# An attention kernel on one Trainium2 core: the run of weighted values at the beginning of the slot

## The chip, the cores and the metric

The kernel runs on one core of a Trainium2 chip. The metric is the device time of one execution in microseconds (us), as the median of several runs.

## What is computed

Cross-attention for 128 sequences of 128 queries and 128 keys, width 256, 16 heads of 16 features, with a causal mask, a projection of the output, a residual and a normalisation without weights:

```python
Q = relu(queries @ Wq + bq)
K = relu(keys @ Wk + bk)
V = relu(values @ Wv + bv)
scores = einsum('hbqd,hbkd->hbqk', Q_, K_) / d ** 0.5
scores = where(key_masks == 0.0, NEG, scores)
scores = where(tril == 0.0, NEG, scores)
attn = softmax(scores, axis=-1)
out = einsum('hbqk,hbkd->hbqd', attn, V_)
out = queries + relu(out @ Wo + bo)
return (out - mean(out)) / (std(out) + EPS)
```

All is float32. The kernel splits float32 operands into two or three parts of fewer bits, so that fast matmuls give the accuracy.

## The kernel before

The work is a hand-written software pipeline. Each engine has one program, a list of **slots** n = 0 to 151; in slot n each stage works on its own sequence, a fixed number of slots behind the first. Four sequences make a **group** (512 tokens), for which loads, splits and the filling of the stacks are done at once, so the slots with n mod 4 = r = 0, 1, 2, 3 differ. Within a slot there are four **chunks** c of four heads. Slots 24 to 119 are a loop over eight slots, the others are written out. The engines are tied by counting semaphores alone: `wait(engine, semaphore, value)` holds an engine's whole queue until the count is reached, and `then_inc` raises it when an instruction is done. So an instruction that waits also holds everything behind it on its engine.

What the engines do in slot n, in the order of their queues:

- **TensorE**, chunk by chunk: `scores_t` (sequence n-9, L493 and L496: scores with the keys on the partitions, shifted by the row maxima, into `st_bank`), `scores` (sequence n-7, L479 and L482, into `s_bank`, for the maxima), in chunks 0 and 1 half a projection of Q or K (`project_qk`, L443). In chunk 0 also the transpose of `shift_parts` (sequence n-8, L538) and then the **run of weighted values** `weighted_v` of sequence n-10 (L507, four calls of four matmuls, into `pv_bank`). In chunk 2 the output projection of sequence n-16 (L547 and L550, which in a slot with r=0 wait for `o_lo` of their group), in chunk 3 the projection of V of sequence n-2 (L455 and L458) and, at r=0, the key sums (L563).
- **ScalarE**: per chunk the exponential `probs<-st_bank` (L633), which waits for `scores_t` of its chunk and, since `probs` has one buffer a chunk, for the weighted values of the sequence before. After that of chunk 0 come, at r=0, `o_hi` (L639, the upper part of the normalised output `o_all` of a group), the evacuation `o_raw<-pv_bank` (L647) and, at r=1, a split of the context. The other chunks hold `v_aug` (L655), `proj` (L664), a split of x and the last step of the normalisation (L673).
- **VectorE**: the maxima `neg_max<-s_bank` per chunk (L733), after the fourth `shift_parts` (L740, L742), the copy of the transposed shift (L759), at r=0 `var_n` (L764) and `o_lo` (L787: `o_all` less `o_hi`, both in SBUF), residual and statistics (L721 to L727), and casts for the split of Q and K (`first_part` L704, `second_part` L708).
- **GpSimd**: the subtractions of these splits (L878, L884, L863, L867) and at r=3 the multiplication `o_all` by `recip_all` (L913, two instructions), which waits for DMAs.
- **SyncE** issues all DMAs from one queue: at r=1 seven DMAs of `fill_stack` into `stack_q` (L347, L350), which wait for `scores_t` of the slot before, then in each slot the DMA of `shift` into `stack_q` (L366), which waits for L759 and for which `scores_t` of the next slot waits, then loads, denominators and reciprocals.

The waits on which the steps below rest:

```python
# weighted_v (TensorE)
wait(pe, exp_done, s.chunks(NC * b + c + 1))
# the exponential (ScalarE)
wait(act, st_ready, s.chunks(NC * b + c + 1))
wait(act, pv_ready, s.chunks(NC * (b - 1) + c + 1))
# o_hi (ScalarE)
wait(act, mult_done, s.at(2 * (g + 1), 4))
# the transpose (TensorE)
wait(pe, parts_done, s.seqs(b + 1))
# fill_stack (SyncE)
wait(sp, st_ready, s.chunks(NC * G * (g - 1)), True)
```

Of the kernel before, what the change touches and what calls it, by code (L numbers as in the profile page):

```python
# [40 lines left out]
ACT = mybir.ActivationFunctionType  # L41
# [3 lines left out]
NB = 128  # L45
# [4 lines left out]
G = 4  # L50
NG = NB // G
GT = G * P
CH = 4
NC = NH // CH
# [18 lines left out]
LC = 9  # L73
# [34 lines left out]
def wait(eng, sem, value, alone=False):  # L108

    if not isinstance(value, int) or value > 0:  # L110
        eng.wait_ge(sem, value)
        if alone and not isinstance(value, int):
            eng.nop(nofuse=True)
# [12 lines left out]
def build(nc, xT, cT, x, wq, wk, wv, wo, bqk, bvo, mask_q, mask_k, wo_plain, out):  # L126
# [6 lines left out]
    with ExitStack() as ctx:  # L133
# [47 lines left out]
        o_raw = [sb(f"o_raw{j}", [P, NC, GT]) for j in range(2)]  # L181
# [31 lines left out]
        pv_bank = bank("pv_bank")  # L213
# [16 lines left out]
        den_in = sem("den_in")  # L230
        num_in = sem("num_in")
# [14 lines left out]
        pv_ready = sem("pv_ready")  # L246
# [7 lines left out]
        o_evac = sem("o_evac")  # L254
# [41 lines left out]
        def tok(b):  # L296

            return slice((b % G) * P, (b % G) * P + P)
# [125 lines left out]
        def _(pe):  # L424
# [74 lines left out]
            def weighted_v(s, b, c):  # L499

                wait(pe, exp_done, s.chunks(NC * b + c + 1))
                if c == 0:
                    wait(pe, o_evac, s.seqs(b))
                    if b % 2 == 0:
                        wait(pe, v_evac, s.at(b // 2 + 1, RING // 2))
                for j in range(CH):
                    mm = pe.matmul(pv_bank[2 * D * j:2 * D * (j + 1), c * P:(c + 1) * P],  # L507
                                   v_aug[:, b % RING, CH * c + j, :], probs[:, c, j * P:(j + 1) * P],
                                   start=True, stop=True)
                mm.then_inc(pv_ready, 1)  # L510
# [14 lines left out]
            def slot(s):  # L525
                n, r = s.n, s.n % G
                for c in range(NC):
                    if s.has(n - LC, NB):
                        scores_t(s, c)
                    if s.has(n - LB, NB):  # L530
# [3 lines left out]
                    b = n - LB - 1  # L534
# [5 lines left out]
                    b = n - LW  # L540
# [14 lines left out]
                    g = (n - 4) // G  # L555
# [8 lines left out]
                                               start=(t == 0), stop=(t == KT - 1))  # L564
                        mm.then_inc(ksum_ready, 1)

                    b = n - LC - 1
                    if c == 0 and s.has(b, NB):
                        for cc in range(NC):
                            weighted_v(s, b, cc)  # L570
                if n == FLAG_SLOT + 1:

                    pe.wait_ge(key_bias_done, 2 * NG)
# [28 lines left out]
        def _(act):  # L602
# [21 lines left out]
            def slot(s):  # L624
                n, r = s.n, s.n % G
                for c in range(NC):
                    b = n - LC
                    if s.has(b, NB):
                        if c == 0 and b % G == 0:
# [5 lines left out]
                    g = (n - 16) // G  # L635
                    if c == 0 and r == 0 and s.has(g, NG):
                        wait(act, mult_done, s.at(2 * (g + 1), 4))
                        wait(act, wo_ready, s.seqs(G * g))
                        act.activation(o_hi[:], o_all[:], ACT.Copy).then_inc(o_hi_done, 1)  # L639
                    b = n - LC - 1  # L640
                    if c == 0 and s.has(b, NB):
                        g = b // G
                        wait(act, pv_ready, s.chunks(NC * (b + 1)))
                        if b % G == 0:
                            wait(act, den_in, s.at(16 * (g - 1), 32))
                            wait(act, num_in, s.at(16 * CH * (g - 1), 32 * CH))
                        act.activation(o_raw[g % 2][:, :, tok(b)], pv_bank[:].rearrange("p (c t) -> p c t", c=NC),  # L647
                                       ACT.Copy).then_inc(o_evac, 1)
                    if c == 0 and r == 1 and s.has(n // G, NG):
                        split_c(n // G, s)  # L650
                    b = n - 1 - LV
# [6 lines left out]
                    if c == 2 and s.has(n, NB):  # L658
                        g, t, tensor = n // G, r % 2, r // 2
# [6 lines left out]
                    g = n // G + 1  # L666
                    if c == 3 and r == 1 and s.has(g, NG):
                        split_x(g, s)
                    g = (n - 21) // G
# [295 lines left out]
```

## Time and profile before

| | |
|---|---|
| median of 3 runs | 1075.73 us (1075.58 to 1077.05) |
| profiled execution, its own time | 1074.03 us |
| its span, first to last instruction | 1072.3 us |
| TensorE matmuls busy | 901.0 us (84%) |
| VectorE busy | 770.5 us (72%) |
| ScalarE busy | 650.5 us (61%) |
| GpSimd busy | 598.0 us (56%) |
| mean granted TensorE clock | 0.972 of 2.4 GHz |
| 16 DMA engines, share of the span | 71.8% |

The span is shorter than the time by what lies before the first and behind the last instruction (1.7 us). In the rows PE is TensorE's matmuls, PEld its weight loads, DVE VectorE, ACT ScalarE, POOL GpSimd, SP SyncE and SPq its DMA queue. "a<-b" is a tile written and one read; "L507" is a line of the kernel. A bracket behind a row is idle time of the engine ahead of the instruction, and what ended it. Matmuls are pipelined, so the difference of two starts tells more than a duration.

### The profile page before, as it was taken

How to read it: one execution, taken by the hardware profiler on the slowest of the kernel's cores; microseconds unless marked ns; L12 is line 12 of the kernel's file. 1: busy time of each engine (PE TensorE's matmuls, PEld its weight loads, DVE VectorE, ACT ScalarE, POOL GpSimd, SP SyncE). 2: the span in 40 equal slices, each digit the busy share in tenths (PEclk: the TensorE clock that was granted, in tenths of full speed). 3: DMA queues.
4: the chain of work that ended last, by engine and by line, in shares of the span. 5: the costliest groups of instructions: out<-in, count | busy, mean ns of one | idle time of the engine just before them, and what ended most of it. 6: DMA issues, size and time to landing. Idle time of an engine off the chain costs nothing.

```text
span 1072.3 us, 34432 instructions
## 1 busy us (share of the span) xinstructions
PE 901.0 (84%) x12162; PEld 746.2 (70%) x12162; DVE 770.5 (72%) x1709; ACT 650.5 (61%) x1061; POOL 598.0 (56%) x432
## 2 busy tenths in 40 slices
PE   3479888888898899889898898988989998887752
PEld 2367677777777777777777777777777777776642
DVE  3156676777887777787877778878877778877742
ACT  2236646666666767666666666666667666655551
POOL 4454555565665655665665555656656556654111
PEclk9979999999999999999999999999999999999985
DMA  6765667777777787777777787777777887766542
GB/s 133 176 193 166 172 177 203 203 216 206 203 215 204 214 222 220 204 220 205 203 217 193 217 238 196 217 209 204 213 204 216 220 222 213 211 188 165 131 99 83
DMA packets 150686, 209.34 MB, mean 195 GB/s; under 512 B 33838, under 2 KB 68717, under 8 KB 150638
## 3 DMA queue, kind: packets, MB, share of 16 engines
q1 hardware_dynamic: 150638, 208.69, 71.8%
q8 instruction: 31, 0.51, 0.2%
q14 instruction: 17, 0.14, 0.0%
HBM read 68.19 MB, written 17.83 MB: 80 GB/s over the span
## 4 chain that ended last, share of the span: by engine, by line
PE 32%; DVE 20%; DMA 13%; issue 10%; SPq 6%; ACT 3%; DVEq 1%; POOL 1%; ACTq 0%; POOLq 0%
DMA stack_q<-shift 11%; PE qk_bank L443 7%; DVE neg_max L733 7%; PE pv_bank L507 6%; PE st_bank L493 5%; PE misc_bank L550 4%; PE s_bank L479 4%; ACT o_hi L639 3%; DVE shift_parts L742 3%; SPq L347 3%; DVE stats L725 2%; DVE z L721 2%; DVE shift_parts L740 2%; PE v_bank L458 2%; DVE o_lo L787 1%
## 5 line engine op out<-in xcount | busy, mean ns | idle before, releaser
L633 ACT ACTIVATE probs<-st_bank,key_bias 128x512 f32<-128x512 f32 x512 | 352.5, 690 | 337.8 <-PE pv_bank L507 306.1
L733 DVE TENSOR_REDUCE neg_max<-s_bank 128x4 f32<-128x512 f32 x512 | 345.4, 681 | 110.0 <-PE s_bank L482 108.6
L878 POOL TENSOR_TENSOR rest<-proj,part 128x512 f32<-128x512 f32 x128 | 170.7, 1354 | 149.7 <-DVE part L704 146.3
L493 PE MATMUL st_bank<-stack_q,stack_k 128*128 128x128 bf16 x2048 | 204.0, 222 | 58.8 <-DMA stack_q<-shift 58.5
L493 PEld LDWEIGHTS st_bank<-stack_q,stack_k 128*128 128x128 bf16 x2048 | 117.7, 98 | 134.2 <-DMA stack_q<-shift 65.4
L913 POOL TENSOR_TENSOR o_all<-o_all,recip_all 128x512 f32<-128x512 f32 x64 | 81.2, 1290 | 221.4 <-DMA recip_all<-recip_dram 221.4
L479 PE MATMUL s_bank<-stack_k,stack_q 128*128 128x128 bf16 x2048 | 199.8, 221 | 4.1 <-DMA stack_k<-part 3.1
L884 POOL TENSOR_TENSOR part<-rest,part 128x512 bf16<-128x512 f32 x128 | 158.9, 1261 | 56.2 <-DVE part L708 56.2
L479 PEld LDWEIGHTS s_bank<-stack_k,stack_q 128*128 128x128 bf16 x2048 | 142.1, 99 | 6.3 <-issue 4.7
L507 PE MATMUL pv_bank<-probs,v_aug 128*32 128x128 f32 x4096 | 143.7, 281 | 1.1 <-issue 0.2
L482 PE MATMUL s_bank<-tail_qk,id_bf 128*128 128x152 bf16 x512 | 118.1, 231 | 0.0
L496 PE MATMUL st_bank<-tail_kq,id_bf 128*128 128x152 bf16 x512 | 117.8, 230 | 0.0
L507 PEld LDWEIGHTS pv_bank<-probs,v_aug 128*32 128x32 f32 x4096 | 108.9, 112 | 5.3 <-issue 3.4
L664 ACT ACTIVATE proj<-qk_bank,bias_qk 128x512 f32<-128x512 f32 x128 | 89.1, 696 | 28.9 <-PE qk_bank L443 28.9
L863 POOL TENSOR_TENSOR xT_lo<-xT_raw,xT_hi 128x1024 fp32r<-128x1024 f32 x32 | 76.1, 2378 | 18.1 <-ACT xT_hi L611 11.8
L550 PE MATMUL misc_bank<-w_hi,o_hi 128*128 128x256 f32 x256 | 84.4, 330 | 0.0
L458 PE MATMUL v_bank<-w_hi,cT_hi 128*128 128x256 f32 x256 | 83.9, 328 | 0.0
L673 ACT ACTIVATE z<-z,neg_mean_rstd,rstd 128x256 f32<-128x256 f32 x128 | 77.2, 610 | 10.6 <-DVE neg_mean_rstd L773 10.6
L867 POOL TENSOR_TENSOR cT_lo<-cT_raw,cT_hi 128x1024 fp32r<-128x1024 f32 x32 | 76.3, 2386 | 9.8 <-ACT cT_hi L618 7.9
L647 ACT ACTIVATE o_raw<-pv_bank 128x512 f32<-128x512 f32 x128 | 76.0, 594 | 2.9 <-PE pv_bank L507 2.1
L443 PE MATMUL qk_bank<-xT_hi,w_hi 128*128 128x512 f32 x128 | 61.7, 482 | 16.8 <-POOL xT_lo L863 16.0
L443 PE MATMUL qk_bank<-cT_hi,w_hi 128*128 128x512 f32 x128 | 62.9, 491 | 15.4 <-ACT proj L664 11.8
(90 smaller groups left out, 1864.9 us busy)
## 6 DMA issues: line engine op xcount, KB each, us to landing
stack_q<-part SPq DMA_DIRECT2D x192, 256.0 KB
stack_k<-part SPq DMA_DIRECT2D x192, 256.0 KB, 4.1
xT_raw<-xT SPq DMA_DIRECT2D x32, 512.0 KB, 4.4
cT_raw<-cT SPq DMA_DIRECT2D x32, 512.0 KB, 4.5
x_rows<-x SPq DMA_DIRECT2D x32, 512.0 KB, 3.5
o_all<-o_raw SPq DMA_DIRECT2D x128, 128.0 KB, 4.0
recip_all<-recip_dram SPq DMA_DIRECT2D x128, 128.0 KB, 2.9
out<-z SPq DMA_DIRECT2D x32, 512.0 KB, 3.2
```

The costliest lines, as they stand in the source:

```text
L443: mm = pe.matmul(qk_bank[:], (w_hi, w_lo)[b][tensor][:, k, t * P:(t + 1) * P], src[a][:, k, :], start=(j == 0), stop=(j == 5))
L458: mm = pe.matmul(dst, src[a][:, k, tok(b)], (w_hi, w_lo)[c][2][:, k, :], start=False, stop=(j == 5))
L479: pe.matmul(s_bank[c % 2][:, (h % CH) * P:(h % CH + 1) * P], stack_q[g % 2][:, h, tok(b)], stack_k[g % 2][:, h, tok(b)], start=(h % CH == ...
L482: pe.matmul(tail(s_bank[c % 2]), id_bf[:], tail_qk[:].unsqueeze(1).to_broadcast([P, CH, NT]), start=False, stop=True).then_inc(s_ready, 1)
L493: pe.matmul(st_bank[c % 2][:, (h % CH) * P:(h % CH + 1) * P], stack_k[g % 2][:, h, tok(b)], stack_q[g % 2][:, h, tok(b)], start=(h % CH == ...
L496: pe.matmul(tail(st_bank[c % 2]), id_bf[:], tail_kq[:].unsqueeze(1).to_broadcast([P, CH, NT]), start=False, stop=True).then_inc(st_ready, 1)
L507: mm = pe.matmul(pv_bank[2 * D * j:2 * D * (j + 1), c * P:(c + 1) * P], v_aug[:, b % RING, CH * c + j, :], probs[:, c, j * P:(j + 1) * P], ...
L550: mm = pe.matmul(dst, (o_hi, o_lo)[a][:, k, tok(b)], (w_hi, w_lo)[m][3][:, k, :], start=False, stop=(j == 5))
L633: act.activation(probs[:, c, :], st_bank[c % 2][:], ACT.Exp, bias=key_bias[:, b % RING:b % RING + 1], scale=D ** -0.5).then_inc(exp_done, 1)
L733: dve.tensor_reduce(neg_max[:, b % 2, CH * c:CH * c + CH], s_bank[c % 2][:].rearrange("p (h k) -> p h k", k=P), AX.X, ALU.max, negate=True ...
L878: pool.tensor_tensor(rest[:, t, :], proj[tensor][:, t, :], parts[tensor][0][:, t, :], ALU.subtract).then_inc(rest_done, 1)
L884: pool.tensor_tensor(parts[tensor][2][:, t, :], rest[:, t, :], parts[tensor][1][:, t, :], ALU.subtract).then_inc(part3_done, 1)
```

## The change

The run of weighted values of sequence n-10 moves on TensorE from behind the first chunk's scores, half projection and transpose to the head of the slot. On ScalarE its evacuation `o_raw<-pv_bank` moves with it, ahead of the first exponential and of `o_hi`. Nothing is added or removed, and VectorE, GpSimd and SyncE keep their programs.

```diff
@@ TensorE, slot
                 for c in range(NC):
+                    b = n - LC - 1
+                    if c == 0 and s.has(b, NB):
+                        for cc in range(NC):
+                            weighted_v(s, b, cc)
                     if s.has(n - LC, NB):
                         scores_t(s, c)
...
                         mm.then_inc(ksum_ready, 1)
 
-                    b = n - LC - 1
-                    if c == 0 and s.has(b, NB):
-                        for cc in range(NC):
-                            weighted_v(s, b, cc)
@@ ScalarE, slot
                 for c in range(NC):
+                    b = n - LC - 1
+                    if c == 0 and s.has(b, NB):
+                        g = b // G
+                        wait(act, pv_ready, s.chunks(NC * (b + 1)))
+                        if b % G == 0:
+                            wait(act, den_in, s.at(16 * (g - 1), 32))
+                            wait(act, num_in, s.at(16 * CH * (g - 1), 32 * CH))
+                        act.activation(o_raw[g % 2][:, :, tok(b)], pv_bank[:].rearrange("p (c t) -> p c t", c=NC),
+                                       ACT.Copy).then_inc(o_evac, 1)
                     b = n - LC
                     if s.has(b, NB):
...
                         act.activation(o_hi[:], o_all[:], ACT.Copy).then_inc(o_hi_done, 1)
-                    b = n - LC - 1
-                    if c == 0 and s.has(b, NB):
-                        g = b // G
-                        wait(act, pv_ready, s.chunks(NC * (b + 1)))
...
```

What stands in TensorE's queue in chunk 0 of a slot before, from the end of the first scores to the first weighted values (the rows of L111 are registers and waits):

```order
L482 MATMUL s_bank<-tail_qk,id_bf 128x4x38
L111 ISA x2
L443 MATMUL qk_bank<-xT_hi,w_hi 128x512
L443 MATMUL qk_bank<-xT_hi,w_lo 128x512
L443 MATMUL qk_bank<-xT_lo,w_hi 128x512
L111 REGISTER_ALU x2
L538 MATMUL misc_bank<-id_bf,shift_parts 32x128
L111 REGISTER_ALU x2
L111 ISA
L507 MATMUL pv_bank<-probs,v_aug 32x128 x4
```

And with the change, in the same slot, where the transpose is L542:

```order
L443 MATMUL qk_bank<-xT_hi,w_hi 128x512
L443 MATMUL qk_bank<-xT_hi,w_lo 128x512
L443 MATMUL qk_bank<-xT_lo,w_hi 128x512
L111 REGISTER_ALU x2
L542 MATMUL misc_bank<-id_bf,shift_parts 32x128
L493 MATMUL st_bank<-stack_q,stack_k 128x128 x4
L496 MATMUL st_bank<-tail_kq,id_bf 128x4x38
```

The transpose is now followed by the scores of chunk 1; the run of L507 stands at the head of the slot.

ScalarE's queue around `o_hi`, before:

```order
L633 ACTIVATE probs<-st_bank,key_bias 128x512 [waits pv_ready,st_ready] x2
L639 ACTIVATE o_hi<-o_all 128x1024 [waits wo_ready,mult_done]
L647 ACTIVATE o_raw<-pv_bank 128x4x128 [waits pv_ready]
L633 ACTIVATE probs<-st_bank,key_bias 128x512 [waits pv_ready,st_ready]
L655 ACTIVATE v_aug<-v_bank 128x32x16 [waits pv_ready,v_ready]
```

And with the change, where the exponential is L642, `o_hi` L648 and the evacuation L634:

```order
L642 ACTIVATE probs<-st_bank,key_bias 128x512 [waits pv_ready,st_ready]
L634 ACTIVATE o_raw<-pv_bank 128x4x128 [waits pv_ready]
L642 ACTIVATE probs<-st_bank,key_bias 128x512 [waits pv_ready,st_ready]
L648 ACTIVATE o_hi<-o_all 128x1024 [waits wo_ready,mult_done]
L642 ACTIVATE probs<-st_bank,key_bias 128x512 [waits pv_ready,st_ready]
L655 ACTIVATE v_aug<-v_bank 128x32x16 [waits pv_ready,v_ready]
```

The evacuation has moved from behind `o_hi` to ahead of the first exponential of the slot.

## Rows read from the trace of the kernel before

**Rows 1.** Waits of TensorE and ScalarE, 200 to 1000 us: total us, times, longest us

```profile
ACT probs L633 <- PE pv_bank L507: 252.4, 106, 4.2
...
PE st_bank L493 <- DMA stack_q<-shift: 44.1, 31, 2.3
...
PE misc_bank L538 <- DVE shift_parts L742: 24.1, 25, 1.6
...
PE misc_bank L547 <- DVE o_lo L787: 14.2, 26, 2.3
```

**Rows 2.** Timeline of TensorE, slot r=0: start us, us, instructions, idle time ahead

```profile
521.65 0.23 PE L538 MATMUL misc_bank<-id_bf,shift_parts 128*32 128x128 bf16 x1 [0.96 <-DVE shift_parts L742]
...
521.90 1.08 PE L507 MATMUL pv_bank<-probs,v_aug 128*32 128x128 f32 x32
...
525.41 0.28 PE L547 MATMUL misc_bank<-bias_parts,ones_bf 128*128 128x256 bf16 x1 [0.41 <-DVE o_lo L787]
```

**Rows 3.** Timeline of VectorE, slots r=0 and r=1

```profile
520.33 1.19 DVE L742 TENSOR_TENSOR shift_parts<-neg_max,shift_parts 128x16 bf16<-128x16 f32 x1
...
524.11 1.23 DVE L787 TENSOR_TENSOR o_lo<-o_all,o_hi 128x1024 fp32r<-128x1024 f32 x1 [0.94 <-ACT o_hi L639]
...
531.40 0.20 DVE L759 COPY shift<-misc_bank 32x128 bf16<-32x128 bf16 x1
```

**Rows 4.** Timeline of SyncE's queue, end of slot r=0

```profile
526.79 3.84 SPq L347 DMA_DIRECT2D stack_q<-part  x6
```

**Rows 5.** Chain of waits, 519 to 537 us: start us, us, what

```profile
531.70 4.43 DMA stack_q<-shift
```

**Rows 6.** Timelines of GpSimd and ScalarE, slot r=0

```profile
518.98 2.51 POOL L913 TENSOR_TENSOR o_all<-o_all,recip_all 128x512 f32<-128x512 f32 x2 [5.50 <-DMA recip_all<-recip_dram]
...
521.45 2.82 POOL L884 TENSOR_TENSOR part<-rest,part 128x512 bf16<-128x512 f32 x2
...
523.03 1.05 ACT L639 ACTIVATE o_hi<-o_all 128x1024 fp32r<-128x1024 f32 x1
```

**Rows 7.** Timelines of four engines, the group at 215 us

```profile
215.09 2.98 POOL L913 TENSOR_TENSOR o_all<-o_all,recip_all 128x512 f32<-128x512 f32 x2 [7.16 <-DMA recip_all<-recip_dram]
...
218.03 2.28 POOL L884 TENSOR_TENSOR part<-rest,part 128x512 bf16<-128x512 f32 x2
...
218.18 1.06 ACT L639 ACTIVATE o_hi<-o_all 128x1024 fp32r<-128x1024 f32 x1 [0.86 <-POOL o_all L913]
...
219.27 2.12 DVE L787 TENSOR_TENSOR o_lo<-o_all,o_hi 128x1024 fp32r<-128x1024 f32 x1 [1.18 <-ACT o_hi L639]
...
221.45 0.28 PE L547 MATMUL misc_bank<-bias_parts,ones_bf 128*128 128x256 bf16 x1 [2.29 <-DVE o_lo L787]
```

**Rows 8.** Timelines of GpSimd and VectorE, the group at 640 us

```profile
640.13 2.52 POOL L913 TENSOR_TENSOR o_all<-o_all,recip_all 128x512 f32<-128x512 f32 x2 [5.00 <-DMA recip_all<-recip_dram]
...
646.75 1.21 DVE L787 TENSOR_TENSOR o_lo<-o_all,o_hi 128x1024 fp32r<-128x1024 f32 x1
```

**Rows 9.** Busy time by window: us, PE busy (x), PEclk, DMA share, GB/s

```profile
100.60:107.40 6.80, 4.79 (x58) 0.75 0.82 227
165.90:172.70 6.80, 4.70 (x58) 0.75 0.90 240
219.10:225.90 6.80, 4.51 (x67) 1.00 0.52 156
989.40:996.20 6.80, 4.50 (x81) 1.00 0.88 242
1002.00:1008.80 6.80, 4.41 (x64) 0.75 0.48 146
534.60:541.40 6.80, 5.25 (x78) 1.00 0.97 258
```

**Rows 10.** Chain of waits, 155 to 180 us, at either clock

```profile
170.47 1.71 PE pv_bank L507 x32
...
177.92 0.87 PE pv_bank L507 x32
```

More of the change, by code:

```diff
@@ L639, in slot @@
                         act.activation(o_hi[:], o_all[:], ACT.Copy).then_inc(o_hi_done, 1)
-                    b = n - LC - 1
-                    if c == 0 and s.has(b, NB):
-                        g = b // G
-                        wait(act, pv_ready, s.chunks(NC * (b + 1)))
[L644 to L648, printed above, removed]
                     if c == 0 and r == 1 and s.has(n // G, NG):
```

## The prediction

> **What bounds the kernel now.** I began with where TensorE (PE in the rows) stands idle in the steady stretch, 200 to 1000 us of the trace [rows 1]: 44.1 us for the DMA that brings `shift` into `stack_q`, 24.1 us for `shift_parts`, 14.2 us for `o_lo`; each comes once in a group of four sequences. The largest wait of all is ScalarE's (ACT), 252.4 us for the weighted values, but it costs nothing by itself. Then I read one group engine by engine. I count slots by r = n mod 4 and call the first score matmuls of a slot its start. On TensorE [rows 2], in slot r=0, the transpose waits 0.96 us for `shift_parts` and runs at 521.65, the run of weighted values follows at 521.90 and takes about 1.0 us, and the output projection waits 0.41 us for `o_lo` (525.41). At the start of slot r=2 it waits for the `shift` DMA: 44.1 us over 31 waits is 1.4 us each, over the 26 groups of the stretch 1.7. With these waits gone TensorE would be busy throughout, so it is not the bound.
>
> VectorE (DVE) gives the chain [rows 3]. `o_lo` ends at 524.11 + 1.23 = 525.35. From there to the copy of `shift` of slot r=1 at 531.40 its timeline shows no idle time (the next instruction of its queue stands ready each time). The `shift` DMA follows at 531.70 and takes 4.43 us until it releases slot r=2 [rows 5]. SyncE's queue is level with it: its DMAs into `stack_q` go out from 526.79, after the fourth transposed scores of slot r=0; six of them take 3.84 us [rows 4], and a seventh, of zeros, comes before that of `shift`. Both branches begin at the end of `o_lo`. So **the end of `o_lo` sets the group**, and the question is what sets `o_lo`.
>
> GpSimd (POOL) does [rows 6]. Its multiplication of `o_all` starts when a DMA lands (518.98) and takes 2.5 us; ScalarE's `o_hi` could follow at 521.5, but its exponential ahead of it waits for the weighted values, so it starts only at 523.03 and ends at 524.08. This looks like 1.5 us to be gained in each group. But GpSimd's L884 runs from 521.45 to 524.27, and VectorE's operations that read two tensors from SBUF are stretched beside GpSimd's: `shift_parts` L742 is an operation on 16 columns and takes 1.19 us, until the multiplication ends [rows 3, 6].
>
> **The trace has the changed order once already** [rows 7]. In the group at 215 us VectorE was early, the transpose had nothing to wait for, and `o_hi` started at 218.18, 0.1 us after the multiplication (215.09 + 2.98 = 218.07), as it would after the change. `o_lo` was issued at 219.27 and took 2.12 us where it takes 1.23 otherwise, to 221.39; GpSimd's pair of L884 had run on to 220.31. From the start of the multiplication to the end of `o_lo` it is 6.30 us there, against 525.35 - 518.98 = 6.37 in the ordinary group. An `o_lo` that was asked for almost 1 us earlier ended 0.07 us earlier.
>
> The Trainium skill, page "SBUF — State Buffer", section "Who interferes with whom", says that a VectorE instruction with two SBUF inputs and a GpSimd one that reads SBUF exclude each other and that the order of issue decides which waits. By that rule the 1.5 us are worth nothing here as long as the second L884 is issued first; without it the sum would be that of the second rival below. The rows above agree with the rule.
>
> **The change, part by part.**
> - *Transpose.* The run (1.0 us) and the first scores now stand ahead of it, so its 0.96 us wait goes: `shift_parts` has been ready by then. TensorE has spare time, so this buys nothing; the wait moves to the output projection.
> - *Exponential and `o_hi`.* The exponential of chunk 0 needs the run of the sequence before, which is now done; 252.4 us of ScalarE's waits go [rows 1]. `o_hi` starts 0.1 us after the multiplication, the evacuation of `pv_bank` (0.6 us) now ahead of the exponential and done before. `o_lo` ends 0.07 us earlier, at 27 groups 2 us at the most; I count 0.
> - *The run waits for the last exponential of the slot before.* Between that exponential's scores and the run stand the scores and the value projection of chunk 3. Nothing on ScalarE is later than before, so I take no wait (bounds 0 and 0.2 us).
> - *Slot r=1 to r=2.* The next run now fills 1.0 of the 1.4 to 1.7 us of the DMA wait; about 0.5 us of slack stays, and the DMA decides as before.
> - *Late groups.* In three groups VectorE came late to the multiplication; in the one at 640 us `o_lo` ended 7.8 us after its start (646.75 + 1.21 - 640.13) and not 6.3 [rows 8]. VectorE's fourth maximum now comes 1 us earlier, and these go: at most 3 x 1.5, I take 3 us.
> - *One long idle stretch.* What TensorE does ahead of the output projection is now done sooner by the transpose's wait and by the run that has left the place, and `o_lo` is not earlier. The wait at L547 grows from 0.41 to 0.41 + 0.96 + 1.0, about **2.4 us in each group**; [rows 7] has 2.29.
>
> The last one is dangerous because of TensorE's clock. The trace has five idle stretches of 2.0 to 2.4 us [rows 9] (the first 2.0 to 2.4 us of each of those windows; busy time and clock stand in the row). After three of them the granted clock went from 2.4 to 1.2 GHz, so that the mean of 6.8 us is 0.75, that is 3.4 us at half speed; after two it stayed. The waits of some 1.5 us that now stand in every group are not followed by one, as in the last row. Price of one fall: the run of weighted values takes 1.71 us at the slow clock and 0.87 at the fast one [rows 10]. At that ratio 3.4 us of slow clock does the work of 1.7, a loss of 1.7 us. The 0.5 us of slack before slot r=2 comes off, and some of the slow stretches will begin while TensorE still waits, which slows nothing: I take 1.1 us. It can't hide on the other branches, since the DMAs into `stack_q` wait for scores that are among the slowed matmuls, and the copy of `shift` now waits for a transpose that stands 1 us further back. The bounds are 0 (all of it in slack) and 1.7 us.
>
> **The sum.** 27 groups, a fall in three of five: 16 x 1.1 = 17.6 us, less 3 us for the late groups: +14.6 us. The profiled execution took 1074.0 us, which gives 1088.7; the median of the runs is 1.7 us above it, and for that I forecast 1075.7 + 14.6 = **1090 us**. A change of 0.2%, 2.1 us, is about what a measurement of this kernel can tell from none.
>
> **Rivals.**
> 1. *The long wait is there and the clock stays.* Two of the five stretches speak for it, and a wait that comes out nearer 2.0 than 2.4 us would too. Then only the late groups count: 1075.7 - 3 = 1073. The skill's page "TensorE: Matmul & The Clock Gate", section "Why this matters for your kernels", warns of idle stretches longer than these only; by it this rival would be the case, and three of the five windows are against it.
> 2. *`o_lo` gets in ahead of the second L884* (the side of faster). It is missed by little: in [rows 7] L884 started at 218.03 and its second half, at 2.28 / 2, at about 219.17, `o_lo` was issued at 219.27. If `o_lo` were issued 0.1 us sooner or L884 held up by a VectorE operation before it, `o_lo` would end 1.1 us earlier. At 27 groups: 27 x 1.0 = 27 us, with the late groups 1046. The idle stretch would be 1.4 us and no clock would fall. Against it: both times hang on the end of the same multiplication, so the order should come out the same in each group.
> 3. *The clock falls in every group*, if the stretches are 2.6 us and later waits add to them: 27 x 1.3 - 3 = 32 us, 1108.
>
> **Chances.** Forecast 0.55 (its own range 1080 to 1100), rival 1 0.22, rival 2 0.15, rival 3 0.08. The range 1062 to 1108 holds the forecast, rivals 1 and 3 and a mixture of rival 2 with falls; 1046 is left out. Slower by over 0.2%: forecast and rival 3, 0.63. Faster: rival 2 and half of rival 1, 0.26. Within 0.2%: the rest of rival 1, 0.11.
>
> **What the profile after would show.** ScalarE's wait for `pv_bank` of L507 near nothing; TensorE's wait for `shift_parts` near 0; its wait for `o_lo` some 2.4 us a group, 65 us instead of 14.2; its wait for the DMA down by 1 us a group; `o_lo` 2.1 us long on average. The clock line between 200 and 1000 us, now 9 throughout, would have dips. If `o_lo` stays near 1.2 us long and starts 1 us earlier, rival 2 is true and I am wrong; if the clock line stays flat, rival 1.

## The result and the profile after

The changed kernel takes **1060.19 us** (median of 4 runs, 1057.10 to 1063.12); the kernel before, run beside it, takes 1075.65 us (4 runs, 1070.77 to 1077.05). The ratio is 0.9864, with a 95% interval of 0.9819 to 0.9908: faster by 1.4%, where 1090 us was forecast. The profiled execution took 1061.86 us, with a span of 1060.1 us, 12.2 us less than before.

The page of the changed kernel, its span, busy times and granted clock in 40 slices:

```profile
span 1060.1 us, 34456 instructions
...
PE 922.3 (87%) x12162; PEld 756.6 (71%) x12162; DVE 812.2 (77%) x1709; ACT 669.9 (63%) x1061; POOL 602.2 (57%) x432
...
PEclk9989999999999999999999999999999999999975
```

The clock line is as flat as before. VectorE is busy 41.7 us longer, though it does the same work; 33.8 us of this are L740, the short cast ahead of `shift_parts` (74.9 us in all, 41.1 before), which now often stands waiting for GpSimd. The waits of 200 to 1000 us (total us, times, longest), which answer to [rows 1]:

```profile
ACT o_raw L634 <- PE pv_bank L507: 115.1, 89, 2.9
ACT probs L642 <- PE st_bank L496: 103.0, 145, 2.1
...
PE misc_bank L551 <- DVE o_lo L787: 35.8, 27, 2.5
...
PE st_bank L493 <- DMA stack_q<-shift: 11.0, 25, 2.2
PE misc_bank L542 <- DVE shift_parts L742: 6.6, 15, 0.7
```

As forecast, TensorE's waits for the DMA and for `shift_parts` are mostly gone (44.1 to 11.0, 24.1 to 6.6 us). The wait for `o_lo` has grown, but to 35.8 us and not to 65. ScalarE's wait for the weighted values, forecast near nothing, has moved to the evacuation L634 and is still 115.1 us.

Why not is seen in two groups side by side. The first is the group at 546 us; timelines of GpSimd, VectorE, ScalarE and TensorE of the changed kernel:

```profile
546.19 3.03 POOL L913 TENSOR_TENSOR o_all<-o_all,recip_all 128x512 f32<-128x512 f32 x2 [5.73 <-DMA recip_all<-recip_dram]
549.19 2.27 POOL L884 TENSOR_TENSOR part<-rest,part 128x512 bf16<-128x512 f32 x2
...
546.11 0.17 DVE L740 CAST shift_parts<-neg_max 128x16 bf16<-128x16 f32 x1
...
547.42 0.68 DVE L704 CAST part<-proj 128x1024 bf16<-128x1024 f32 x1
...
548.75 0.50 DVE L764 TENSOR_SCALAR var_n<-mean_var 128x4 f32<-128x4 f32 x1
550.43 2.11 DVE L787 TENSOR_TENSOR o_lo<-o_all,o_hi 128x1024 fp32r<-128x1024 f32 x1 [1.18 <-ACT o_hi L648]
...
549.34 1.06 ACT L648 ACTIVATE o_hi<-o_all 128x1024 fp32r<-128x1024 f32 x1 [1.42 <-POOL o_all L913]
...
552.60 0.28 PE L551 MATMUL misc_bank<-bias_parts,ones_bf 128*128 128x256 bf16 x1 [2.31 <-DVE o_lo L787]
```

This is the group that I forecast, and it repeats [rows 7]: `o_hi` 0.1 us behind the multiplication, `o_lo` issued at 550.43, beaten by the second half of L884 and stretched to 2.11 us, its end 6.35 us after the multiplication's start, TensorE idle for 2.31 us. The second is the group at 665 us, the same engines:

```profile
665.09 2.52 POOL L913 TENSOR_TENSOR o_all<-o_all,recip_all 128x512 f32<-128x512 f32 x2 [5.31 <-DMA recip_all<-recip_dram]
667.57 3.87 POOL L884 TENSOR_TENSOR part<-rest,part 128x512 bf16<-128x512 f32 x2
...
665.45 0.95 DVE L740 CAST shift_parts<-neg_max 128x16 bf16<-128x16 f32 x1
666.43 1.20 DVE L742 TENSOR_TENSOR shift_parts<-neg_max,shift_parts 128x16 bf16<-128x16 f32 x1
667.56 0.68 DVE L704 CAST part<-proj 128x1024 bf16<-128x1024 f32 x1
...
668.90 0.39 DVE L764 TENSOR_SCALAR var_n<-mean_var 128x4 f32<-128x4 f32 x1
669.20 1.22 DVE L787 TENSOR_TENSOR o_lo<-o_all,o_hi 128x1024 fp32r<-128x1024 f32 x1
...
667.72 1.06 ACT L648 ACTIVATE o_hi<-o_all 128x1024 fp32r<-128x1024 f32 x1 [0.46 <-POOL o_all L913]
...
670.47 0.28 PE L551 MATMUL misc_bank<-bias_parts,ones_bf 128*128 128x256 bf16 x1 [0.46 <-DVE o_lo L787]
```

Here the cast L704 (0.68 us) and the first half of L884 start together at 667.56, and that half ends later than without it. `var_n`, an operation on 4 columns, takes 0.39 us: it stands waiting for that half. When the half ends, at about 669.2, `o_lo` is the next instruction of VectorE's queue with `o_hi` already there; it starts at 669.20 with no idle time before it, and now the second half of L884 waits for it (the pair takes 3.87 us instead of 2.27). `o_lo` takes 1.22 us and ends 5.33 us after the multiplication's start. The projection follows after 0.46 us of idle time. I call the first kind **lost** and the second **won**.

Which of the two comes goes with how early VectorE is. In the lost group L740 was issued before the multiplication started (546.11), VectorE is through with `shift_parts` when the first half of the multiplication ends, so the cast L704 slips in between the two halves (547.42; the multiplication takes 3.03 us for 2.52), `var_n` is over early, and nothing of VectorE's stretches the first half of L884. In the won group VectorE is 0.4 us later: L740 is issued 0.36 us after the multiplication's start and waits for its first half (0.95 us), L742 waits for the second, and the cast comes beside L884. Of the 28 groups from the second to the twenty-ninth, L740 was issued before the multiplication in 12, and all 12 are lost; it was issued 0.02 to 0.59 us after it in 16, and 13 of these are won. In the other three a third thing happens: the cast itself loses to the first half of L884, though both are issued within 0.01 us as in the won groups, and `o_lo` ends at 6.36 us, as late as in a lost group; they are counted as lost. What settles that race is not shown.

The cost of each, by windows of the changed kernel from one multiplication's start to the next (us, busy time and count of five engines, PEclk, DMA share, GB/s):

```profile
333.16:364.30 31.14, 28.66 (x364) 23.84 (x358) 25.06 (x52) 20.63 (x33) 18.54 (x14) 0.95 0.75 206
...
546.19:576.62 30.43, 27.84 (x388) 22.96 (x380) 25.29 (x54) 20.71 (x33) 18.54 (x14) 1.00 0.75 208
665.09:694.09 29.00, 27.95 (x388) 23.01 (x385) 25.21 (x54) 20.81 (x33) 19.14 (x13) 1.00 0.80 221
```

A lost group takes 30.4 us, a won one 29.0, and a lost one in which the clock falls 31.1. Over 24 groups of the steady stretch, from the start of the first multiplication to that of the one behind the last, it is 727.7 us before (276.58 to 1004.27) and 715.6 us after (273.22 to 988.77): a gain of 12.1 us, which is that of the span. By kinds: 13 won groups of 29.16 us on average against 30.15 in an ordinary group before give 13 x 0.99 = 12.9 us; three late groups before, of 31.42 to 31.74 us, are gone, 4.2 us; eight lost groups of 30.37 us cost 8 x 0.22 = 1.8; three lost groups with a fall of the clock, of 31.17 us on average, cost 3.1. Sum: 12.2 us.

### The profile page after: what moved, and what is told of

Read it like the earlier page. It is cut to its first block and busy times, and to the rows that moved or that the text cites. A ratio compares the mean times of both kernels' runs of the same rounds, so it can differ in the third digit from the quotient of the medians.

```text
span 1060.1 us, 34456 instructions
## 1 busy us (share of the span) xinstructions
PE 922.3 (87%) x12162; PEld 756.6 (71%) x12162; DVE 812.2 (77%) x1709; ACT 669.9 (63%) x1061; POOL 602.2 (57%) x432
## 5 line engine op out<-in xcount | busy, mean ns | idle before, releaser
L642 ACT ACTIVATE probs<-st_bank,key_bias 128x512 f32<-128x512 f32 x512 | 350.9, 686 | 143.8 <-PE st_bank L496 134.4
L878 POOL TENSOR_TENSOR rest<-proj,part 128x512 f32<-128x512 f32 x128 | 159.6, 1267 | 149.5 <-DVE part L704 145.9
L913 POOL TENSOR_TENSOR o_all<-o_all,recip_all 128x512 f32<-128x512 f32 x64 | 85.6, 1359 | 227.3 <-DMA recip_all<-recip_dram 227.3
L884 POOL TENSOR_TENSOR part<-rest,part 128x512 bf16<-128x512 f32 x128 | 168.3, 1335 | 37.6 <-DVE part L708 37.1
L634 ACT ACTIVATE o_raw<-pv_bank 128x512 f32<-128x512 f32 x128 | 76.4, 597 | 137.0 <-PE pv_bank L507 134.8
L507 PE MATMUL pv_bank<-probs,v_aug 128*32 128x128 f32 x4096 | 141.1, 279 | 0.0
L507 PEld LDWEIGHTS pv_bank<-probs,v_aug 128*32 128x32 f32 x4096 | 105.7, 111 | 14.3 <-ACT probs L642 0.3
L551 PE MATMUL misc_bank<-bias_parts,ones_bf 128*128 128x256 bf16 x128 | 36.0, 282 | 60.9 <-DVE o_lo L787 57.6
L673 ACT ACTIVATE z<-z,neg_mean_rstd,rstd 128x256 f32<-128x256 f32 x128 | 75.3, 595 | 10.7 <-DVE neg_mean_rstd L773 10.6
L740 DVE CAST shift_parts<-neg_max 128x16 bf16<-128x16 f32 x128 | 74.9, 585 | 4.4
```

The source lines that it names most:

```text
L642: act.activation(probs[:, c, :], st_bank[c % 2][:], ACT.Exp, bias=key_bias[:, b % RING:b % RING + 1], scale=D ** -0.5).then_inc(exp_done, 1)
L878: pool.tensor_tensor(rest[:, t, :], proj[tensor][:, t, :], parts[tensor][0][:, t, :], ALU.subtract).then_inc(rest_done, 1)
L884: pool.tensor_tensor(parts[tensor][2][:, t, :], rest[:, t, :], parts[tensor][1][:, t, :], ALU.subtract).then_inc(part3_done, 1)
L913: pool.tensor_tensor(o_all[:, t, :], o_all[:, t, :], recip_all[:, t, :], ALU.mult).then_inc(mult_done, 1)
```

## Experiments

*The port* stands for what GpSimd and VectorE must have one after the other when both work on SBUF, as in the rows above. The theory: the time hangs on the end of `o_lo`, and that on who has the port, `o_lo` or the second half of L884. The rivals: what gained was TensorE's order (run and transpose in new places), or the late groups alone. All kernels were compared with the kernel before in the same round.

**1. Only `o_hi` early.** The kernel before, `o_hi` moved ahead of the first exponential; TensorE keeps its order.

```diff
@@ ScalarE, slot (the kernel before)
                 for c in range(NC):
+                    g = (n - 16) // G
+                    if c == 0 and r == 0 and s.has(g, NG):
+                        wait(act, mult_done, s.at(2 * (g + 1), 4))
+                        wait(act, wo_ready, s.seqs(G * g))
+                        act.activation(o_hi[:], o_all[:], ACT.Copy).then_inc(o_hi_done, 1)
...
-                        act.activation(o_hi[:], o_all[:], ACT.Copy).then_inc(o_hi_done, 1)
```

> The kernel before, with one edit on ScalarE: at r=0 `o_hi` stands ahead of the first exponential of the slot, so that it starts as soon as the multiplication is done. TensorE keeps its old order. Theory (port): the gain comes from `o_lo`, which is now asked for while `var_n` waits for the port, and gets the port ahead of GpSimd's second L884. With the old order VectorE always comes late to the multiplication, so this should happen in nearly every group: `o_lo` issued 4.1 us and ended 5.3 us after the start of the multiplication in over 24 of 28 groups (before: 5.1 and 6.4), a group 29.2 us long instead of 30.3, and 1046 to 1055 us in all. Rival (TensorE's order): the gain comes from the transpose that no longer makes the weighted values wait; then nothing changes here, 1072 to 1078 us, and `o_lo` still ends 6.4 us after the start.

Measured: 1062.72 us against 1074.64, ratio 0.9891 (0.9857 to 0.9925). `o_lo` won in 20 of 28 groups; in five of the other eight the cast L704 lost to a half of L884. The waits, 200 to 950 us:

```profile
PE misc_bank L538 <- DVE shift_parts L742: 20.8, 23, 1.6
...
PE misc_bank L547 <- DVE o_lo L787: 3.2, 6, 0.8
```

An early `o_hi` gains 1.1% without any change on TensorE, but less than expected: `o_lo` ends 5.3 us after the multiplication's start, while the projection starts only at 5.8 to 5.9. TensorE isn't there yet, since its wait for the transpose and the run of weighted values still stand ahead (20.8 us, and only 3.2 us of waiting for `o_lo`).

**2. The change, `o_hi` late.** The change with `o_hi` behind the exponential of chunk 1.

```diff
-                    if c == 0 and r == 0 and s.has(g, NG):
+                    if c == 1 and r == 0 and s.has(g, NG):
                         wait(act, mult_done, s.at(2 * (g + 1), 4))
```

> The changed kernel, with `o_hi` put behind the exponential of chunk 1, about 1 us later. TensorE keeps its new order. Theory (port): `o_lo` is asked for when the second L884 has begun, in every group, and ends 6.4 us after the start of the multiplication as before the change; the gain is gone but for the late groups: 1072 to 1078 us, and up to 1085 if the longer wait of the output projection makes TensorE's clock fall more often. Rival (TensorE's order): the gain stays, 1057 to 1064 us.

Measured: 1074.04 us (10 runs, 1068.84 to 1076.93) against 1074.64, ratio 0.9988 (0.9964 to 1.0012): the whole gain of the change is gone. From the multiplication's start at 547.22 us `o_hi` and `o_lo` stand as follows in the timelines:

```profile
551.22 1.05 ACT L648 ACTIVATE o_hi<-o_all 128x1024 fp32r<-128x1024 f32 x1
...
552.30 1.30 DVE L787 TENSOR_TENSOR o_lo<-o_all,o_hi 128x1024 fp32r<-128x1024 f32 x1 [0.88 <-ACT o_hi L648]
...
553.65 0.28 PE L551 MATMUL misc_bank<-bias_parts,ones_bf 128*128 128x256 bf16 x1 [1.51 <-DVE o_lo L787]
```

`o_lo` ends at 6.38 us here, as in [rows 3, 6], and at 6.27 to 6.41 us in every group from 240 us on. TensorE's new order alone is worth nothing that can be measured (0.4% at most by the interval).

**3. `o_lo` always wins.** The change, and GpSimd's second half of L884 waits for `o_lo`.

```diff
@@ GpSimd, third_of
                 for t in range(KT):
+                    if t == 1 and tensor == 0 and s.has((s.n - 15) // G, NG):
+                        wait(pool, o_lo_done, s.groups((s.n - 15) // G + 1))
                     pool.tensor_tensor(parts[tensor][2][:, t, :], rest[:, t, :], parts[tensor][1][:, t, :],
```

> The changed kernel, with a wait on GpSimd: the second half of L884 of the Q parts waits for `o_lo`, so that `o_lo` has the port in every group. Theory (port): 13 of 28 groups have this already; the other 15 gain 1.0 us each and their long waits of the output projection (2.4 us) shrink to 1.3, so no clock falls in the steady stretch: 1060 - 15 - 3 = 1042, between 1038 and 1050 us. Rival (TensorE's order): the wait on GpSimd holds up its queue by 1 to 2 us a group, and the time is the same or longer, 1060 to 1075 us.

Measured: 1042.52 us (1041.39 to 1045.73) against 1074.64, ratio 0.9693 (0.9661 to 0.9724). An added wait takes 1.7% off the changed kernel. All `o_lo` of the kernel (the instructions of tile `o_lo` on VectorE: shortest, median and longest in ns):

```profile
L787 DVE TENSOR_TENSOR o_lo<-o_all,o_hi x32: 1205/1214/1227, 120.2 to 1025.7; 128x1024 fp32r<-128x1024 f32 x32
```

And TensorE's wait for them, 200 to 950 us:

```profile
PE misc_bank L551 <- DVE o_lo L787: 20.9, 25, 1.6
```

None is stretched any more; in the changed kernel the longest takes 2199 ns. (In three groups the cast L704 still lost to the first half of L884, and `o_lo` ended at 6.12 us.) The longest wait of TensorE is 1.6 us, and the clock doesn't fall between 125 and 970 us.

**4. `o_lo` never wins.** The change, and `o_lo` waits for both halves of L884.

```diff
@@ VectorE, slot
                         wait(dve, o_hi_done, s.groups(g + 1))
+                        if (n - 1) // G < NG:
+                            wait(dve, part3_done, s.at(2 * (2 * ((n - 1) // G) + 1), 8))
                         dve.tensor_tensor(o_lo[:], o_all[:], o_hi[:].bitcast(F32), ALU.subtract).then_inc(o_lo_done, 1)
```

> The changed kernel, with a wait on VectorE: `o_lo` waits for both halves of L884 of the Q parts, so that it loses the port in every group. Theory (port): `o_lo` ends 6.4 us after the start of the multiplication in all groups, the steady groups are 30.3 to 30.5 us long, 1074 to 1078 us; on top of it come falls of TensorE's clock behind the waits of 2.4 us, which now stand in every group: 4 falls in the changed kernel's steady stretch for 15 such waits make 6 to 8 here, each 0.8 to 1.1 us, so 1075 to 1085 us. The forecast's rule of three falls in five would make 16 of them and 1085 to 1095 us. Rival (TensorE's order): 1057 to 1065 us.

Measured: 1099.08 us (1097.40 to 1100.16) against 1074.64, ratio 1.0222 (1.0187 to 1.0257): slower than before, and worse than expected. The timelines around 715 us:

```profile
716.63 2.81 POOL L886 TENSOR_TENSOR part<-rest,part 128x512 bf16<-128x512 f32 x2
719.51 3.25 POOL L880 TENSOR_TENSOR rest<-proj,part 128x512 f32<-128x512 f32 x2
...
719.54 2.21 DVE L789 TENSOR_TENSOR o_lo<-o_all,o_hi 128x1024 fp32r<-128x1024 f32 x1 [1.19 <-POOL part L886]
...
721.80 0.28 PE L551 MATMUL misc_bank<-bias_parts,ones_bf 128*128 128x256 bf16 x1 [2.74 <-DVE o_lo L789]
```

The wait that releases `o_lo` comes with the end of L884 (here L886), and GpSimd's next instruction, the subtraction of K (L880), was issued 0.03 us ahead of it. So `o_lo` lost a second time, 2.21 us long; this is so in every other group. Experiments 3 and 4 have the same instructions but for one wait each, and are 56.6 us apart, 5% of this kernel. Not all of it is who goes first: in experiment 4 VectorE also stands idle for L884, and eight falls of the clock in the steady stretch come on top.

**5. Both halves of L884 behind `o_lo`.** As 3, with the wait at the first half.

```diff
-                    if t == 1 and tensor == 0 and s.has((s.n - 15) // G, NG):
+                    if t == 0 and tensor == 0 and s.has((s.n - 15) // G, NG):
```

> The changed kernel, with both halves of GpSimd's L884 of the Q parts behind `o_lo` (in e3 only the second). Theory (port): `var_n` no longer waits for the first half; `o_lo` starts when VectorE has done maximum, copy and `var_n`, 4.0 us after the start of the multiplication and not 4.1, and ends at 5.1 and not 5.3; 0.2 us a group, 1033 to 1042 us. Rival (GpSimd's queue): the 1.2 us by which L884 and L878 come later reach the DMAs into `stack_q` or the later steps, and the time is 1042 to 1055 us.

Measured: 1089.01 us (1088.16 to 1094.63) against 1074.53, ratio 1.0147 (1.0109 to 1.0184). `o_lo` ends 4.9 to 5.5 us after the multiplication's start in every group of the steady stretch, and the kernel is slower than before and than either expectation. The timelines of VectorE and SyncE behind a multiplication that started at 520.46:

```profile
524.33 1.21 DVE L787 TENSOR_TENSOR o_lo<-o_all,o_hi 128x1024 fp32r<-128x1024 f32 x1
...
528.46 0.71 DVE L740 CAST shift_parts<-neg_max 128x16 bf16<-128x16 f32 x1
529.21 1.09 DVE L742 TENSOR_TENSOR shift_parts<-neg_max,shift_parts 128x16 bf16<-128x16 f32 x1
...
531.26 1.13 DVE L768 TENSOR_SCALAR std_eps<-std 128x4 f32<-128x4 f32 x1 [0.23 <-POOL std L898]
...
534.02 0.20 DVE L759 COPY shift<-misc_bank 32x128 bf16<-32x128 bf16 x1
...
528.11 3.98 SPq L347 DMA_DIRECT2D stack_q<-part  x6
...
534.30 0.67 SPq L366 DMA_DIRECT2D stack_q<-shift  x1
```

Here `o_lo` ends 5.08 us after the multiplication's start, but the DMA of `shift` goes out at 13.84 us; over 24 groups it is 14.1 us on average, and 12.4 in the changed kernel. Two queues are late. SyncE's DMAs into `stack_q` need the part that L884 writes, and it now ends at 527.9 only, so they go out at 528.11. But they and the zeros behind them are issued by 532.95, and the DMA of `shift` waits another 1.35 us (1.5 on average; 0.4 in the changed kernel): what it waits for last is VectorE's copy L759, which ends at 534.22. L759 is late because GpSimd's work, put back by the wait, now runs beside VectorE's short operations of slot r=1: on average L740 takes 0.70 us, L742 1.09 and L768 1.12, where the changed kernel has 0.35, 0.18 and 0.17. The port was cleared for `o_lo` and is taken 3 us later from the chain that leads to the DMA of `shift`.

**6. Experiment 3 with TensorE's old order.** The kernel of experiment 1 and the wait of experiment 3.

```diff
@@ ScalarE: as in experiment 1
@@ GpSimd, third_of (the kernel before)
+                    if t == 1 and tensor == 0 and s.has((s.n - 15) // G, NG):
+                        wait(pool, o_lo_done, s.groups((s.n - 15) // G + 1))
```

> The kernel before with the edit of e1 (`o_hi` ahead of the first exponential) and the wait of e3 (second half of L884 behind `o_lo`): `o_lo` wins the port in every group, with the old order on TensorE. Theory (both parts are needed): `o_lo` ends at 5.3 us, but the output projection starts at 5.8 to 5.9, as in e1, because the transpose's wait and the run of weighted values stand ahead of it; the groups are 29.6 us long, 1048 to 1058 us, 6 to 16 us above e3. Rival (port alone): TensorE's order makes no difference once the port is won, 1040 to 1047 us.

Measured: 1057.10 us (1053.78 to 1058.04) against 1074.53, ratio 0.9835 (0.9810 to 0.9861). The waits, 200 to 950 us:

```profile
PE misc_bank L538 <- DVE shift_parts L742: 21.1, 24, 1.3
```

With `o_lo` winning in 27 of 28 groups, the old order takes 1057.1 us and the new one (experiment 3) 1042.5: 14.6 us. So TensorE's order is worth nothing while `o_lo` is late (experiment 2) and 14.6 us when it is early. TensorE comes to the projection at 5.8 to 5.9 us with the old order and at 5.4 with the new. (This kernel also leaves ScalarE's evacuation in its old place, so the 14.6 us belong to both moves together; they were not taken apart.)

**7. The transpose behind the run, where it stood.** The kernel before with the run of weighted values moved only past the transpose, behind the first scores and the half projection; ScalarE as before.

```diff
@@ TensorE, slot (the kernel before)
                     if c < 2 and s.has(n, NB):
                         project_qk(s, c)
+                    b = n - LC - 1
+                    if c == 0 and s.has(b, NB):
+                        for cc in range(NC):
+                            weighted_v(s, b, cc)
                     b = n - LB - 1
...
-                    b = n - LC - 1
-                    if c == 0 and s.has(b, NB):
-                        for cc in range(NC):
-                            weighted_v(s, b, cc)
```

> The kernel before with one edit on TensorE: the run of weighted values goes ahead of the transpose, but stays behind the first chunk's scores and half projection. ScalarE keeps its order. The transpose's wait no longer holds up the run, so the first exponential and `o_hi` come 1.0 us earlier: `o_hi` from 3.1 to 4.1 us after the start of the multiplication. Theory (port): this is the instant at which the second half of L884 is issued (4.12), so `o_lo` is asked for at 4.15 and still loses: it ends at 6.4 us, and the time is 1071 to 1077 us; if it is issued some hundredths earlier it wins in part of the groups, 1058 to 1068 us, and then in the trace each group with `o_lo` issued by 4.12 ends it at 5.3. Rival (the transpose's wait is what costs): 24 us of waits go, 1050 to 1065 us, whatever `o_lo` does.

Measured: 1076.57 us (10 runs, 1071.54 to 1081.23) against 1074.53, ratio 1.0012 (0.9988 to 1.0036). The time is inside the expected range, but not for the expected reason: `o_lo` wins in 12 of 28 groups (13 in the change), for which 1058 to 1068 us was expected, and nothing is gained. A wait of VectorE, 200 to 950 us:

```profile
DVE shift L759 <- PE misc_bank L542: 23.4, 38, 1.1
```

And two windows from one multiplication's start to the next, a lost and a won group:

```profile
554.32:585.32 31.00, 27.09 (x380) 22.70 (x378) 25.27 (x52) 20.30 (x33) 18.57 (x13) 1.00 0.73 202
615.06:644.97 29.91, 27.36 (x380) 22.87 (x380) 25.40 (x54) 20.20 (x33) 19.15 (x13) 1.00 0.79 213
```

The copy of `shift` now waits for a transpose that comes 2.3 us after the slot's first scores instead of 1.4. SyncE's issue of the `shift` DMA of slot r=2 moves by nearly as much, from 2.2 to 2.9 us after them, and both kinds of groups cost some 0.65 us more than those of the change: won ones 29.81 us on average against 29.16, lost ones 31.04 against 30.37. The run belongs ahead of the scores, where the transpose is not put back by it.

**8 and 9. L884 ahead of the multiplication.** The multiplication waits for a DMA for 5 us while L884 could run; the edit swaps them, once in the change (8) and once in the kernel before (9).

```diff
@@ GpSimd, slot
+                g = n // G + 1
+                if r == 3 and s.has(g - 1, NG):
+                    third_of(s, g - 1, 0)
                 g = (n - 15) // G
                 if r == 3 and s.has(g, NG):
...
-                g = n // G + 1
-                if r == 3 and s.has(g - 1, NG):
-                    third_of(s, g - 1, 0)
```

> The changed kernel, with GpSimd's L884 of the Q parts moved ahead of the multiplication of `o_all`, for whose DMA it waits 5 us a group anyway. No wait is added. Theory (port): after the multiplication GpSimd has nothing that reads SBUF until L878, which waits behind nothing of `o_lo`; `o_hi` ends 3.7 us after the start of the multiplication, `var_n` isn't held up, and `o_lo` starts at about 4.0 and ends at 5.1 us, if L878 hasn't begun; 1033 to 1045 us. If L878's first half takes the place of L884 as the one that is ahead of `o_lo`, it ends at 5.9 to 6.3 us and the time is 1055 to 1075 us. Rival (the time of the changed kernel has nothing to do with the port): 1057 to 1064 us.

> The kernel before with the same edit: L884 of the Q parts ahead of the multiplication, the old order on TensorE and ScalarE. Theory (both are needed): `o_hi` still waits for its exponential and that for the weighted values, and ends at 5.1 us, so `o_lo` ends at 6.2 to 6.4 us: 1068 to 1077 us. Rival (the port alone): with the port free the time falls without the change, to 1045 to 1062 us.

Measured: 1061.43 us (5 runs, 1055.90 to 1068.47) against 1075.83, ratio 0.9856 (0.9830 to 0.9882), which is the time of the change; and 1093.62 us (5 runs, 1089.14 to 1096.27), ratio 1.0169 (1.0142 to 1.0196), a clear miss. Timelines of experiment 9 on GpSimd and VectorE:

```profile
552.75 2.50 POOL L916 TENSOR_TENSOR o_all<-o_all,recip_all 128x512 f32<-128x512 f32 x2
556.14 2.28 POOL L878 TENSOR_TENSOR rest<-proj,part 128x512 f32<-128x512 f32 x2 [0.89 <-DVE part L704]
...
557.87 1.63 DVE L787 TENSOR_TENSOR o_lo<-o_all,o_hi 128x1024 fp32r<-128x1024 f32 x1 [0.55 <-ACT o_hi L639]
```

With L884 gone, GpSimd's next instruction moves up into its place: L878, the subtraction for K. In 9 `o_lo` loses to its second half and ends 6.75 us after the multiplication's start, and the multiplication itself is held back by L884 (it starts 11.3 us after the `shift` DMA's issue instead of 10.7). In 8 `o_lo` wins in 18 of the 24 groups but starts 4.5 us after the multiplication's start, behind the first half of L878; in the other six it loses.

**10. GpSimd clear until `o_lo`.** Experiment 8, and L878 of K waits for `o_lo`.

```diff
@@ GpSimd, rest_of
                 wait(pool, part2_done, s.at(2 * g + tensor, 4))
+                if tensor == 1 and s.has((s.n - 16) // G, NG):
+                    wait(pool, o_lo_done, s.groups((s.n - 16) // G + 1))
@@ GpSimd, slot: as in experiment 8
```

> The kernel of e8 (L884 of the Q parts ahead of the multiplication) with one more wait: L878 of the K parts, which took L884's place in e8, waits for `o_lo`. Theory (port): from the multiplication to `o_lo` GpSimd reads nothing; `var_n` takes 0.2 us and `o_lo` stands at 4.0 to 5.1 us after the start of the multiplication in the groups where VectorE is not ahead, at 4.2 to 5.4 in the others; a group is 28.9 us long and the time 1034 to 1046 us, near e3. Rival (GpSimd's queue): as in e5 the delay of GpSimd's later steps reaches a DMA or VectorE and eats it, 1050 to 1075 us.

Measured: **1038.33 us** (4 runs, 1035.82 to 1039.71) against 1074.42, ratio 0.9672 (0.9639 to 0.9705). The timelines around 675 us:

```profile
675.19 2.52 POOL L918 TENSOR_TENSOR o_all<-o_all,recip_all 128x512 f32<-128x512 f32 x2
680.35 1.16 POOL L880 TENSOR_TENSOR rest<-proj,part 128x512 f32<-128x512 f32 x1 [2.64 <-DVE o_lo L787]
...
679.07 1.21 DVE L787 TENSOR_TENSOR o_lo<-o_all,o_hi 128x1024 fp32r<-128x1024 f32 x1
```

`o_lo` starts 3.88 us after the multiplication's start and ends at 5.09 in this group, as in experiment 5, but the part that SyncE waits for has been written before the multiplication, and GpSimd has two instructions fewer to make up for behind `o_lo`: L742 of slot r=1 takes 0.17 us on average and L768 0.16, and the DMA of `shift` goes out at 11.7 us. The 2.64 us in which GpSimd now stands idle cost nothing. This is the fastest kernel of the study, 3.3% below the kernel before and about 2% below the changed one; its lead over experiment 3 (0.9672 to 0.9693) is within the intervals.

## Why the prediction was wrong

- **What bounds the kernel: right, for this kernel and the changed one.** The end of `o_lo` sets the group. Experiments 2, 3 and 4, which move it by an edit of one or two lines, lie up to 57 us apart. Other branches are close behind: with `o_lo` early, TensorE (experiment 6) or VectorE's copy of `shift` (experiment 5) sets the group.
- **Exponential and `o_hi`: the step that failed.** I counted 0 for it, because "an `o_lo` that was asked for almost 1 us earlier ended 0.07 us earlier", taken from one group [rows 7]. `o_hi` starts 0.1 us behind the multiplication, as forecast; but in 13 of 28 groups `o_lo` gets in ahead of the second half of L884 and ends 1.04 us earlier. The term that I put at 0 came to 12.9 us, and since a won group has no long wait, most of the 17.6 us for the clock went with it. The sentence under rival 2, that the order "should come out the same in each group" since both times hang on the end of the same multiplication, is false: the first half of L884 also hangs on VectorE's cast, and that on how early VectorE is. The sign of this was in the trace of before, in the ordinary group of [rows 3, 6]. The timeline of VectorE before, 520 to 526 us:

```profile
522.78 0.39 DVE L764 TENSOR_SCALAR var_n<-mean_var 128x4 f32<-128x4 f32 x1
```

  It is `var_n` waiting for the first half of L884, until 523.17, just ahead of `o_lo` in VectorE's queue; with `o_hi` done at 522.6, `o_lo` would have gone straight behind it, ahead of the second half. The group at 215 us (with the one at 149 us, of the same kind) was the exception, as the prediction itself says ("VectorE was early"), and I should have asked what its earliness changes. Rival 2 was the true mechanism, in nearly half of the groups; that it would be some of them and not all was luck of tenths of a microsecond, which no step of the prediction foresaw. Its price of about 1.0 us a group was right for those (0.99).
- **The same trace, seen the other way.** The change sends VectorE 0.8 us earlier into the group on average, which turns 12 of 28 groups into the kind of [rows 7]. In experiment 1, where VectorE is as late as before, only three are of this kind, and `o_lo` wins in 20 of 28.
- **The rule on the port.** The Trainium skill, page "SBUF — State Buffer", section "Who interferes with whom", says that the order of issue decides which of the two waits. Experiments 3 and 4 agree: 1042.5 us with `o_lo` first, 1099.1 with it behind. What I had wrong was who issues first, not the rule.
- **Transpose: "buys nothing", right and wrong.** It is right with a late `o_lo` (experiment 2) and wrong by up to 14.6 us with an early one (experiments 3 and 6).
- **The run's wait, and slot r=1 to r=2: right.** No wait for the last exponential shows (0.3 us in all ahead of L507's weight loads), and the wait for the DMA fell from 44.1 to 11.0 us, 1.2 us a group where 1.0 was forecast.
- **Late groups: right,** 4.2 us against the 3 that I took. (A slip without effect: 1074.0 + 14.6 is 1088.6, not 1088.7.)
- **One long idle stretch, and the clock.** The stretch is as forecast where `o_lo` loses, 2.26 to 2.48 us, but in 9 of the 24 groups and not in all. A fall of the clock followed in 3 of these 9, after none of the 15 shorter waits. In the same 24 groups of experiments 2, 4 and 8 it followed in 4 of 4, 8 of 14 and 6 of 6 of the waits of 2.2 us and more, and after no shorter one, so over the four kernels in 21 of 33: the three in five of the prediction holds. Its price was too high, 31.17 - 30.37 = 0.8 us a group and not 1.1, as far as three groups can tell (the eight without a fall spread from 30.1 to 30.9 us). So this term came to 3 x 0.8 = 2.4 us in these 24 groups, not to 17.6, mostly because the long wait was rare. In the experiments where `o_lo` always wins (3, 10) there is no fall in the steady stretch.
- **ScalarE's wait: wrong, at no cost.** It was to be near nothing and stands at 115.1 us ahead of the evacuation, which now comes before the first exponential.
- **Rival 1** (1073, the late groups alone) isn't shown by any kernel as it was meant. Experiment 2 gives its time, but its waits for `o_lo` are mostly 1.5 us and not 2.4.

What stays open: why the clock fell after all six long waits of experiment 8 and after three of nine in the change; and who goes first when both engines are issued within 0.01 us. No run was made for either.

## What to carry to other kernels

When two engines share a port, look at who stands next in each queue at the moment the port comes free, in more than one group of the trace; a short operation with a stretched time (0.39 us for 4 columns) marks the place where the next one in its queue will win. If the order matters, set it with a semaphore and don't leave it to a tenth of a microsecond: one wait on GpSimd, which had time to spare, was worth as much here as the whole change (1.7% and 1.4%). Before holding an engine back, ask who needs its results, and beside whom the work that is put back will then run (experiments 5 and 10 differ in that).

## What was not expected of the hardware

An instruction that stands directly behind one waiting for the port mostly gets it ahead of the other engine's next half: in all 13 won groups `o_lo` was issued within 0.1 us of the first half's end, without idle time ahead, and went first. It isn't a rule: in three groups the cast L704 stood behind the waiting L742 in the same way and lost, and took 1.71 us instead of 0.68. One that came 0.03 or 0.1 us behind the other engine's start waited for that whole instruction (719.54 in experiment 4, 2.21 us instead of 1.22). Operations with one input wait like those with two: the cast L740 took 0.95 us instead of 0.17 (665.45), `var_n` 0.39 instead of 0.15. And GpSimd's multiplication, though its two halves stand one behind the other in its queue, let VectorE's cast in between them (547.42), at a cost to it of 0.5 us.
